# A second buffer for w2, 4 KB packets for the first expert, and eight buffers of normed rows, in an eight-core mixture-of-experts and attention kernel

### What does this kernel compute?

```python
def _L0_ffn_ref(x, gate_w, w1, w2, w3):
    scores = jnp.einsum('td,ed->te', xf, gate_w)
    probs = jax.nn.softmax(scores.astype(jnp.float32), axis=-1)
    weights, idx = jax.lax.top_k(probs, TOP_K)              # TOP_K = 2 of 8 experts
    weights = weights / jnp.sum(weights, axis=-1, keepdims=True)
    x1 = jax.nn.silu(jnp.einsum('td,efd->tef', xf, w1))     # w1, w3: (8, 2048, 1024)
    x3 = jnp.einsum('td,efd->tef', xf, w3)
    out_all = jnp.einsum('tef,edf->ted', x1 * x3, w2)       # w2: (8, 1024, 2048)
    expert_outs = jnp.take_along_axis(out_all, idx[:, :, None], axis=1)
    return jnp.einsum('tkd,tk->td', expert_outs, weights).reshape(orig_shape)

x = x + 0.5 * _L0_ffn_ref(_layernorm(x), gate_w, w1, w2, w3)
x = x + _L0_attn_ref(_layernorm(x), W_q, W_k, gain, bias, log_mix, log_scale)
x = x + 0.5 * _L0_ffn_ref(_layernorm(x), gate_w, w1, w2, w3)
```

### What does the change do?

w2 gets a second place in SBUF. The rows of three blocks use the two places in turns. At the first block of a row, once its w1 and w3 products have ended, the w2 of the next row's first block is asked for, into the other place; within a row w2 is asked for as before, into the row's own place. The index that makes a load move nothing is worked out anew for w2: the first block of a row compares its expert with the last block of two rows before. The scratch of the routing moves to where the second place lies, so the first such load waits until the routing has ended. The first expert's pieces of w1 and w3 are each loaded by four transfers of a quarter of the columns (4 KB per partition in bf16, 16 KB before). The first stage's normed rows go through eight buffers instead of four, and eight tiles instead of seven of the copy of x are waited for ahead of the first gathers. Other buffers move in SBUF and keep their sizes.

```diff
-NXE = 7
+NXE = 8
...
+
+
+def row(i):
+
+    return i // 3
+
+
+def loads_before(n):
+
+    return sum(row(k % NB) % 2 == row(n % NB) % 2 for k in range(n))
...
-        self.w2 = [vbf(65536 + 4096 * i, 2048) for i in range(NW2)]
+        self.w2 = [[vbf(65536 + 32768 * j + 4096 * i, 2048) for i in range(NW2)] for j in range(2)]
         self.w13g = [vbf(4096 * GROUP * i, 2048 * GROUP) for i in range(NP13)]
-        self.w2g = [vbf(65536 + 4096 * GROUP * i, 2048 * GROUP) for i in range(NP2)]
-        self.xst = [vbf(98304 + 4096 * i, 2048) for i in range(2)]
-        self.ht = [vbf(106496 + 1024 * i, 512) for i in range(2)]
-        self.h = vbf(114688, NF * 256)
-        self.sil = [vbf(108544 + 1024 * i, 512) for i in range(3)]
-        self.yst = [vf32(134144 + 4096 * i, D) for i in range(NY)]
-        self.xg = [vbf(158720 + 2048 * i, D) for i in range(NG)]
-
-        self.xt = [vf32(x, D) for x in (155648, 159744, 163840, 167936, 98304, 102400, 106496,
-                                        172032)] + [vf32(65536 + 4096 * i, D) for i in range(8)]
+        self.w2g = [[vbf(65536 + 32768 * j + 4096 * GROUP * i, 2048 * GROUP) for i in range(NP2)]
+                    for j in range(2)]
+        self.xst = [vbf(131072 + 4096 * i, 2048) for i in range(2)]
+        self.ht = [vbf(139264 + 1024 * i, 512) for i in range(2)]
+        self.sil = [vbf(141312 + 1024 * i, 512) for i in range(3)]
+        self.h = vbf(144384, NF * 256)
+        self.yst = [vf32(152576 + 4096 * i, D) for i in range(NY)]
+        self.xg = [vbf(177152 + 2048 * i, D) for i in range(NG)]
+
+        self.xt = [vf32(131072 + 4096 * i, D) for i in range(8)]
+        self.xt += [vf32(65536 + 4096 * i, D) for i in range(8)]
+        self.x1b = [vbf(172032 + 2048 * i, D) for i in range(8)]
+        self.x1f = [vbf(188416 + 2048 * i, D) for i in range(2)]
         self.xnb = [vbf(176128 + 2048 * i, D) for i in range(4)]
         self.xnf = [vbf(184320 + 2048 * i, D) for i in range(2)]
 
...
-        self.oh_lo = vbf(188416, 32 * 128)
...
+        self.oh_lo = vbf(111616, 32 * 128)
...
-        self.s_piece2 = ring(nc, es, "w2_", NP2)
+        self.s_piece2 = [ring(nc, es, f"w2_{j}_", NP2) for j in range(2)]
...
 def piece2(g, m, i, c, end):
     return g.indirect_dma_start(
-        out=m.w2g[c], out_offset=None, in_=m.d_w2,
+        out=m.w2g[row(i) % 2][c], out_offset=None, in_=m.d_w2,
         in_offset=bass.IndirectOffsetOnAxis(ap=column(m.idx2, i * NP2 + c), axis=0),
         bounds_check=end, oob_is_err=False)
 
 
-def first_piece13(g, m, c):
-
-    return g.dma_start(out=m.w13g[c], in_=m.d_w13[c * 128:(c + 1) * 128, :])
+def first_piece13(g, m, c, q):
+
+
+    cols = slice(2048 * q, 2048 * (q + 1))
+    return g.dma_start(out=m.w13g[c][:, cols], in_=m.d_w13[c * 128:(c + 1) * 128, cols])
...
                            ALU.add).then_inc(r.rt, 1)
-    v.scalar_tensor_tensor(from2, cur, float(NP2 * 128), skip, ALU.mult,
-                           ALU.add).then_inc(r.rt, 1)
     v.wait_ge(r.first, 1)
     v.wait_ge(r.rt, 87)
     v.tensor_tensor(from13[:, 0:1], from13[:, 0:1], lost[:, 0:1], ALU.add).then_inc(r.first, 1)
     v.wait_ge(r.first, 2)
-    v.wait_ge(r.rt, 88)
     v.tensor_tensor(m.idx13.rearrange("p (i c) -> p i c", c=NP13),
                     from13.unsqueeze(2).broadcast_to((128, NB, NP13)),
                     m.row13.unsqueeze(1).broadcast_to((128, NB, NP13)),
                     ALU.add).then_inc(r.ready13, 1)
+
+    skip2 = m.r32[12][:, 0:NB]
+    skip23, cur3 = (x.rearrange("p (k t) -> p k t", t=3) for x in (skip2, cur))
+    v.memset(skip23[:, 0:2, 0], 0.0).then_inc(r.second, 1)
+    v.tensor_tensor(skip23[:, 2:8, 0], cur3[:, 2:8, 0], cur3[:, 0:6, 2],
+                    ALU.is_equal).then_inc(r.second, 1)
+    v.tensor_tensor(skip23[:, :, 1:3], cur3[:, :, 1:3], cur3[:, :, 0:2],
+                    ALU.is_equal).then_inc(r.second, 1)
+    v.wait_ge(r.second, 3)
+    v.tensor_scalar(skip2, skip2, SKIP, None, ALU.mult).then_inc(r.second, 1)
+    v.wait_ge(r.second, 4)
+    v.scalar_tensor_tensor(from2, cur, float(NP2 * 128), skip2, ALU.mult,
+                           ALU.add).then_inc(r.rt, 1)
+    v.wait_ge(r.rt, 88)
     v.tensor_tensor(m.idx2.rearrange("p (i c) -> p i c", c=NP2),
                     from2.unsqueeze(2).broadcast_to((128, NB, NP2)),
                     m.row2.unsqueeze(1).broadcast_to((128, NB, NP2)),
@@ -551,11 +577,11 @@
     end2 = g.to_reg(NE * NP2 * 128 - 1)
     g.wait_ge(r.ready13, 1)
     for c in range(NP13):
-        g.wait_ge(m.s_piece[c], 16 * (nth * NB + nth + 1))
+        g.wait_ge(m.s_piece[c], 16 * (nth * NB + 4 * (nth + 1)))
         piece13(g, m, 0, c, end13).then_inc(m.s_piece[c], 16)
     g.wait_ge(r.ready2, 1)
     for c in range(NP2):
-        piece2(g, m, 0, c, end2).then_inc(m.s_piece2[c], 16)
+        piece2(g, m, 0, c, end2).then_inc(m.s_piece2[0][c], 16)
 
...
-    s_row = ring(nc, es, "in_row", 4)
+    s_row = ring(nc, es, "in_row", 8)
...
         for b in range(NT):
             sync.wait_ge(s_norm, b + 1)
             sync.dma_start(out=m.d_xn[b * 128:(b + 1) * 128, :],
-                           in_=m.xnb[b % 4]).then_inc(s_row[b % 4], 16)
+                           in_=m.x1b[b % 8]).then_inc(s_row[b % 8], 16)
...
             g.wait_ge(s_x[t], 16)
         for c in range(NP13):
-            first_piece13(g, m, c).then_inc(m.s_piece[c], 16)
-        for b in range(4):
-            g.wait_ge(s_row[b], 16 * 4)
+            for q in range(4):
+                first_piece13(g, m, c, q).then_inc(m.s_piece[c], 16)
+        for b in range(8):
+            g.wait_ge(s_row[b], 16 * 2)
         g.wait_ge(m.s_x1early, 16 * NXE)
         route_gpsimd(g, m, r, 0)
...
-                if b >= 4:
-                    v.wait_ge(s_row[b % 4], 16 * (b // 4))
-                    v.wait_ge(s_tr, b - 3)
+                if b >= 8:
+                    v.wait_ge(s_row[b % 8], 16 * (b // 8))
+                    v.wait_ge(s_tr, b - 7)
                 v.wait_ge(s_mv, b + 1)
                 v.wait_ge(s_rs, b + 1)
-                v.tensor_scalar(m.xnb[b % 4], m.xt[b], m.mv[:, 2 * b:2 * b + 1],
+                v.tensor_scalar(m.x1b[b % 8], m.xt[b], m.mv[:, 2 * b:2 * b + 1],
                                 m.rs[:, b:b + 1], ALU.subtract, ALU.mult).then_inc(s_norm, 1)
...
             for c in range(NP13):
                 g.wait_ge(m.s_p3, groups_before(gi) + (c + 1) * groups(i) // NP13)
                 piece13(g, m, i + 1, c, end13).then_inc(m.s_piece[c], 16)
+        if i % 3 == 0 and i + 3 < NB:
+
+            if i == 0:
+                g.wait_ge(r.cs, 1)
+            if y0 > 0:
+                g.wait_ge(m.s_yp, y0)
+            for c in range(NP2):
+                piece2(g, m, i + 3, c, end2).then_inc(m.s_piece2[row(i + 3) % 2][c], 16)
         tiles = block_tiles(i)
         for n, st in enumerate(tiles):
             y = y0 + n
-            if n == len(tiles) - 1 and i + 1 < NB:
+            if n == len(tiles) - 1 and row(i + 1) == row(i):
                 g.wait_ge(m.s_yp, y + 1)
                 for c in range(NP2):
-                    piece2(g, m, i + 1, c, end2).then_inc(m.s_piece2[c], 16)
+                    piece2(g, m, i + 1, c, end2).then_inc(m.s_piece2[row(i) % 2][c], 16)
             g.wait_ge(m.s_ya, y + 1)
             g.wait_ge(m.s_yd, y + 1)
...
-                t.wait_ge(m.s_piece[c], 16 * (gi + nth + 2))
+                t.wait_ge(m.s_piece[c], 16 * (gi + 1 + 4 * (nth + 1)))
             elif c % GROUP == 0:
-                t.wait_ge(m.s_piece[c // GROUP], 16 * (gi + nth + 2))
...
             if n >= 2:
@@ -884,12 +919,13 @@
                     elif f % GROUP == 0:
                         t.wait_ge(m.s_hev, 4 * singles_before(gi) + f // GROUP + 1)
                     if f % (2 * GROUP) == 0:
-                        t.wait_ge(m.s_piece2[f // (2 * GROUP)], 16 * (gi + 1))
+                        t.wait_ge(m.s_piece2[row(i) % 2][f // (2 * GROUP)],
+                                  16 * (loads_before(gi) + 1))
                 for half in range(2):
                     lo = (f % 2) * 1024 + half * 512
                     mm = t.matmul(banks(m, n)[half],
                                   m.h[:, f * 256 + n * 128:f * 256 + (n + 1) * 128],
-                                  m.w2[f // 2][:, lo:lo + 512],
+                                  m.w2[row(i) % 2][f // 2][:, lo:lo + 512],
                                   start=(f == 0), stop=(f == NF - 1))
                 if single(i) and f == 5:
                     transpose_hidden(gi, 3)
```

More of the change, by code:

```diff
@@ L177, in __init__ @@
         self.bias = vf32(172032, D)
-        self.oh_lo = vbf(188416, 32 * 128)
[L180 to L183, removed]
-        self.r_incl, self.r_rank, self.r_lt, self.r_slot8, self.r_m = f[0], f[1], f[2], f[3], f[4]
[L185 to L192, removed]
+        self.oh_lo = vbf(111616, 32 * 128)
+        self.oh_hi = [vbf(108544 + 1472 * i, NT * NST) for i in range(2)]
```

(26 more changed lines are left out.)

### What did one profiled run look like?

The page is one execution under the profiler, slowest core; times in us unless marked ns, Lnnn a source line. Parts: engine busy times, 40 slices in busy tenths (PEclk is TensorE's granted clock), DMA queues, the critical chain, the costliest instruction groups (busy, mean ns, idle before and its releaser), DMA issues.

```text
span 2443.1 us, 39628 instructions; the slowest of 8 cores (2344.1 to 2443.1 us)
## 1 busy us (share of the span) xinstructions
PE 2035.9 (83%) x14554; PEld 1365.2 (56%) x14554; DVE 613.8 (25%) x1394; ACT 599.2 (25%) x1145; POOL 622.7 (25%) x537
## 2 busy tenths in 40 slices
PE   1169898889989898976789919979898989898987
PEld 1156556565747474744445416756565656575755
DVE  4341111111111121211776662111111111111111
ACT  2112121212212121211566622212121212122221
POOL 1023122222222222211444413222222222222211
PEclk9999999998989898998898859999998999999999
DMA  8864949494949595952332565677868787877761
GB/s 214 213 148 78 168 84 168 83 168 83 166 89 165 97 160 104 149 106 60 121 117 87 123 153 102 112 145 114 151 111 153 117 152 119 153 119 152 118 137 17
DMA packets 79659, 310.08 MB, mean 127 GB/s; under 512 B 39280, under 2 KB 39280, under 8 KB 67184
## 3 DMA queue, kind: packets, MB, share of 16 engines
q0 software_dynamic: 62768, 256.15, 60.5%
q1 hardware_dynamic: 16704, 51.39, 6.2%
HBM read 1289.00 MB, written 67.11 MB: 555 GB/s over the span
## 4 chain that ended last, share of the span: by engine, by line
PE 59%; DMA 30%; DVE 4%; issue 4%; ACT 1%; SPq 1%; another core or an unknown queue 0%; POOL 0%; DVEq 0%; ACTq 0%; POOLq 0%
DMA arena<-w,idx 25%; PE psc L890 22%; PE ps L813 10%; PE ps L817 10%; PE ps L828 5%; PE ps L824 5%; DMA xnrows<-arena 4%; PE ps L1363 3%; PE ps L1298 2%; PE psc L805 1%; SPq L578 1%; PE psc L841 1%; DVE arena L1120 0%; ACT L1250 0%; DVE arena L466 0%
## 5 line engine op out<-in xcount | busy, mean ns | idle before, releaser
L890 PE MATMUL psc<-arena 128*128 128x512 bf16 x2560 | 615.3, 402 | 161.6 <-DMA arena<-w,idx 161.6
L813 PE MATMUL ps<-arena 128*128 128x256 bf16 x4096 | 532.5, 273 | 14.3 <-DMA arena<-w,idx 8.5
L890 PEld LDWEIGHTS psc<-arena 128*128 128x128 bf16 x2560 | 259.0, 102 | 494.0 <-issue 238.6
L817 PE MATMUL ps<-arena 128*128 128x256 bf16 x4096 | 532.6, 273 | 0.0
L961 DVE TENSOR_TENSOR arena<-ps,arena 128x256 bf16<-128x256 f32 (+1 forms) x576 | 261.7, 455 | 901.1 <-PE ps L817 619.7
L813 PEld LDWEIGHTS ps<-arena 128*128 128x128 bf16 x4096 | 398.5, 98 | 70.4 <-issue 18.0
L817 PEld LDWEIGHTS ps<-arena 128*128 128x128 bf16 x4096 | 401.6, 98 | 47.2
L928 ACT ACTIVATE arena<-ps 128x256 bf16<-128x256 f32 (+1 forms) x576 | 234.0, 407 | 668.0 <-PE ps L813 592.1
L216 POOL DMA_INDIRECT arena<-w,idx x192 | 191.3, 996 | 699.0 <-PE ps L817 580.3
L968 DVE TENSOR_SCALAR arena<-psc,cs 128x512 f32<-128x512 f32 x80 | 60.1, 751 | 729.4 <-PE psc L890 729.4
L941 ACT ACTIVATE arena<-psc,cs 128x512 f32<-128x512 f32 x80 | 55.0, 687 | 712.0 <-PE psc L890 712.0
(11 more groups left out here) (229 smaller groups left out, 1161.8 us busy)
## 6 DMA issues: line engine op xcount, KB each, us to landing
arena<-w POOLq DMA_DIRECT2D x8, 2048.0 KB
arena<-x1acc SPq DMA_DIRECT2D x32, 512.0 KB, 4.6
arena<-x SPq DMA_DIRECT2D x16, 512.0 KB, 16.0
xnrows<-arena SPq DMA_DIRECT2D x32, 256.0 KB, 14.1
x1acc<-arena SPq DMA_DIRECT2D x16, 512.0 KB, 7.7
y<-arena SPq DMA_DIRECT2D x16, 512.0 KB, 5.9
arena<-w,idx POOLq DMA_INDIRECT x288
arena<-xnrows,gidx POOLq DMA_INDIRECT x80
```

Of the source, the lines that this page charges most:

```text
L813: mm = t.matmul(pa[:, 0:256], w[:, dc * 512 + q:dc * 512 + q + 128], x[:, dc * 256:(dc + 1) * 256], start=(dc == 0), stop=(dc == NCH - 1))
L817: mm = t.matmul(pb[:, 0:256], w[:, 4096 + dc * 512 + q:4096 + dc * 512 + q + 128], x[:, dc * 256:(dc + 1) * 256], start=(dc == 0), stop=(d ...
L890: mm = t.matmul(banks(m, n)[half], m.h[:, f * 256 + n * 128:f * 256 + (n + 1) * 128], m.w2[f // 2][:, lo:lo + 512], start=(f == 0), stop=( ...
```

### What were the times without the change?

| | before |
|---|---|
| median of three runs | 2429.35 us (2402.47 to 2437.51) |
| the profiled execution | 2444.62 us, span 2443.1 us on its slowest core (core 4) |
| spans of the eight cores | 2344.1 to 2443.1 us |
| TensorE matmul busy | 2035.9 us (83% of the span) |
| VectorE, ScalarE, GpSimd busy | 613.8, 599.2, 622.7 us |
| granted TensorE clock, mean of core 4 | 0.931 |
| moved by DMA | 310.08 MB, mean 127 GB/s |
| first product of the first pass starts | 156.25 us |
| first product of the second pass starts | 1473.12 us |

### Did it help?

The edit saved 6.4% of the run time.

The changed kernel takes 0.936 of the time of the kernel before (95% interval 0.927 to 0.946). Its median is 2281.57 us. Some runs of either kernel, the profiled one of the kernel before among them, were lengthened by a lower clock on the cores of one die; the changed kernel's undisturbed runs lie between 2254 and 2284 us. The profiled execution took 2253.9 us, with a span of 2252.4 us on core 4, where the kernel before had 2443.1 us. Faster was forecast, 2165 us with a range of 2120 to 2235 us; by the two profiled spans the gain was 191 us where 281 us had been forecast. That 191 us is the slowest core's; the spans of cores 0 to 3 fell by 158 us on average, which is nearer to the ratio (0.064 of 2429.35 us is 155 us).

What follows compares the result with a forecast made beforehand. Rows were taken as bound by TensorE except for w2 waits at each change of expert: 2443 - 278 (rows) + 20 (given back) - 23 (ahead of the passes) = 2162 us; predicted 2165 us, range 2120 to 2235 us.

Steps and rivals of the forecast that it cites:

- the second place removes the old wait: At each change of expert, w2 products waited 161.6 us in all; a second place lets w2 be asked for 76 us before the row ends.
- nearly all of the 278 us as gained: Rows of both passes: time above 103.9 us a row, 152 us in the first pass and 126 us in the second, nearly all saved.
- only 20 us given back: Rows of both passes: 20 us taken off the gain for late pieces and disturbed clocks, as DMA work must fit into 104 us.
- The time of a row without waits, 103.9 us: First row of the first pass, w2 in time, read as 156.25 to 260.19 us; taken as the length of every row.
- The gains outside the passes, 15 and 8 us: Small packets and eight buffers let norms end earlier: 15 us gained ahead of the first pass, 8 us ahead of the second.
- The rival, that DMA delivers w1 and w3 late: In each row, nearly full DMA engines deliver w1 and w3 later; kernel stays at about 2425 us; chance of within 2%: 0.03.
- the 0.9 forecast: Rows of blocks: DMA share expected to rise from about 0.75 to 0.9 when a row's loads must fit into 104 us.

### Why was the prediction right on the side and wrong in the size?

The kernel took 0.936 of the old time, where 2165 us, 0.89, had been forecast. The gain comes from asking for w2 early. It stayed small for two reasons. TensorE still waits for requests that move nothing and complete behind the early load; this costs 67 us over the two passes on the slowest core. And a row without waits takes 107.4 us and not the 103.9 us that the forecast counted on, so 48 us of the forecast gain were not there.

**That the second place removes the old wait: right.** The w2 products of a row's first block waited 161.6 us in all for their weights before the change and don't wait now. With both places kept but w2 asked for as late as before, the wait was 162.3 us again and the kernel took 0.986 of the old time. Early asking is the main cause of the gain: the two passes became 86 and 68 us shorter on the slowest core, of 191 us in all, and 84 and 44 us on the mean of cores 0 to 3, of 158 us.

**That nothing takes its place, "nearly all of the 278 us as gained", with only 20 us given back: wrong, the first reason for the miss.** The prediction looked at when the large loads are asked for and needed, and found them in time. It didn't look at the requests that move nothing. Each block still asks for its w2, w1 and w3, with an index beyond the bounds where the expert stays the same, and TensorE waits for the completion of that request. In the changed kernel the single block's empty request for w2 is issued on GpSimd's queue 11 us behind the 4 MB of the next row's w2. In the second row it was complete 20.3 us after its issue. Its packets of 4 bytes started at 316.2 us, when the last 16 KB packet of the 4 MB had ended at 314.8 us and nearly all packets of the outputs asked for in between had been started. TensorE waited 46.0 us for this in all, 14 times, once in each row that has a next row, and ran at a mean clock of 0.72 for about 10 us behind one such wait. Two runs settle it. With only the empty w2 requests left out, and the loads that move bytes kept in their order, the single block's wait was gone and the kernel took 2215 us, 0.912 of the old time. With the empty w1 and w3 requests left out too it took 2195 us, 0.904, against 0.936 for the change as made. So empty requests cost about 0.032 of the old time, some 78 us; the two profiled spans, 2252.4 and 2189.4 us, differ by 63 us. The 2195 us lie inside the forecast range of 2120 to 2235 us. Both kernels would use wrong weights in a row with two experts, so they measure the cost and are no general kernels.

The Trainium skill's page DMA: Bandwidth & Descriptors, in its section on queues, rings and completion order, says in its paragraph on the requests of SyncE and ScalarE that on each DMA engine descriptors are consumed in ring order, and that the semaphore's increment is a strongly ordered write, which lands only after every earlier write of that DMA engine. By that rule an empty request completes no sooner than the load ahead of it. The traces agree, for GpSimd's queue: an empty request took 20.3 us behind 4 MB, and its packets came behind theirs.

**The time of a row without waits, 103.9 us: wrong, the second reason.** It was measured from 156.25 us, the start of one group in the chain of waits, while the first w1 product had started at 148.74 us. With every empty request left out, TensorE was busy without a gap over four rows at full clock, and a row took 107.4 us. That is 3.5 us a row, 56 us over 16 rows, that were never there to be gained; 7.5 us of them come back, since the first pass also began earlier than was read. Over both passes the prediction expected a gain of 258 us (278 less 20 given back) and 154 us came. The row's own length accounts for 48 us of the difference. The other 56 us of it are time above 107.4 us a row, 76 us in all where 20 had been allowed. The empty requests make up 67 of the 76 us: with all of them left out the two passes took 1726.7 us, 1794.1 us in the changed kernel.

**The gains outside the passes, 15 and 8 us: right in the first, too small in the second.** The first pass starts 15.4 us earlier (148.74 to 133.34 us). The norms now end at about 55 instead of 107 us, but only 15 us of this arrive: GpSimd then waits 65.9 us for the copy of x to HBM, which no run changed. Either part of the change brings most of the gain. With four buffers again and 4 KB packets the norms ended at 74 us and the pass began at 136.3 us; with eight buffers and 16 KB packets it began at 131.6 us. Between the passes 21.6 us were gained on the slowest core, but 17 us of them stand at a granted clock of 0.81 that only two cores of the old kernel's trace had. On the mean of cores 0 to 3, which did not have it, the gain was 16.5 us, still twice the 8 us forecast. With 16 KB packets back, the time between the passes was 359 us on the mean of eight cores, as before the change (360 us), against 344 us with 4 KB. So the packets give about 15 us there, by one execution of each kernel, and no gain in the first stage beside eight buffers. The Trainium skill's same section says that a DMA engine goes round its queues and switches only at packet boundaries, where a packet is typically some 9 to 17 descriptors. By that rule a small transfer waits for less where the large one goes in pieces of 4 KB, if a packet holds as many of them as of pieces of 16 KB. The trace agrees in part: with pieces of 16 KB VectorE waited 22.2 us on the slowest core for residual rows that came late, with 4 KB 0.7 us, but only four of the eight cores show this wait.

Outside the passes 37 us came on the slowest core where 23 had been forecast, in the passes 154 where 258 had been, so 90 us of the forecast 281 are missing.

**The rival, that DMA delivers w1 and w3 late: wrong.** With no empty request left, the w1 products of all 16 rows waited 4.5 us in all on the slowest core, at the starts of the two passes. The DMA share was 0.87 over four rows, close to the 0.9 forecast.

**One experiment missed as well, by the same oversight.** With the next row's w2 asked for behind the single block's empty request the kernel was expected at 2170 to 2200 us and took 2389 us. The single block stopped waiting, but now the third block's empty requests for w1 and w3 stood behind the 4 MB, and TensorE waited 113.5 us for them, up to 15.1 us at a time, for weights that it already had. So the order among requests decides most of the gain: the same bytes and buffers took 0.983 of the old time in that order, and 0.936 in the change as made.

### What carries over to other kernels?

Before a load is asked for earlier, list every later request in the same queue that some engine waits for, those that move nothing too: in these traces each completed only behind the bytes ahead of it. If a request can be empty, wait for it only where it isn't, or place it, and every other one that is waited for soon, ahead of the large load; no run here does either for rows with more than one expert. Take the time of a stage without waits between two events of one kind, the end of the same product in two rows, and look at the start in the timeline, since the chain of waits doesn't list every product of a stage. Before a difference between two traces is put down to an edit, compare the granted clock of each stage on each core.

### What did the runs show of the hardware?

An indirect DMA that moves nothing completed 20.3 us after its issue behind 4 MB and the outputs of a tile, and held TensorE though its data were there. Two such requests took the 16 DMA engines 0.2 us of their own. Eight cores moved a row's weights at a DMA share of 0.87 (150 GB/s on one core) with TensorE busy all the time at a granted clock of 1.00 over 429.5 us. The 1.2 GHz level is seen inside the rows of blocks only in and behind a wait (mean clock 0.65 over 20 us before the change, 0.72 over 10 us after it). A wait of 5.8 us was followed by ten microseconds at 0.72, an estimated 2.8 us more than its own length. A third granted clock, 0.81, held for 148 and 133 us on two cores of one die in the attention of the kernel before, and on no core of the changed kernel or of the six experiments.
